# Graph block on one core: the joined stage's preamble interleaved with its first chunk, loads in another order

**Trace summary.** How to read it: one execution, slowest core, us unless ns; L and a number is a source line. 1 busy time by engine, 2 the same in 40 slices (tenths; PEclk the granted TensorE clock), 3 DMA queues, 4 the chain that set the end, 5 groups by cost and what they waited for, 6 DMA issues and landing times. The chain is left out here.

```text
span 4252.1 us, 76618 instructions
## 1 busy us (share of the span) xinstructions
PE 3328.4 (78%) x17378; PEld 2228.3 (52%) x17379; DVE 2888.3 (68%) x5751; ACT 2098.0 (49%) x4438; POOL 1846.7 (43%) x2019
## 2 busy tenths in 40 slices
PE   7883157878888787778863788888887199999998
PEld 5663135545555555555532555555554166666666
DVE  5678659989999999999983566766664133333333
ACT  4555458878877787778841232222221033333333
POOL 0000547767767677767732243434343022222222
PEclk9995569999999999999986898989988599999999
DMA  2223334444445454445664112121211612222221
GB/s 80 87 78 112 89 79 118 124 119 122 125 118 123 119 124 123 121 118 121 113 117 109 46 50 59 46 60 45 63 41 31 234 33 34 34 32 33 34 33 28
DMA packets 383501, 358.66 MB, mean 84 GB/s; under 512 B 169267, under 2 KB 342965, under 8 KB 382948
## 3 DMA queue, kind: packets, MB, share of 16 engines
q1 hardware_dynamic: 297524, 178.07, 16.8%
q0 software_dynamic: 68944, 161.55, 16.2%
q10 hardware_dynamic: 16704, 15.45, 1.3%
HBM read 281.34 MB, written 73.61 MB: 83 GB/s over the span
## 5 line engine op out<-in xcount | busy, mean ns | idle before, releaser
L782 POOL DMA_INDIRECT g_got<-t_table,g_idx x896 | 1010.2, 1127 | 265.9 <-issue 242.7
L926 PE MATMUL g_acc_ps<-g_got,g_sel 128*128 128x260 f32 x1792 | 478.8, 414 | 176.8 <-DVE g_got L1371 136.1
L1314 DVE TENSOR_TENSOR_SCAN m_h<-m_decay,m_state,m_drive 128x448 f32<-128x448 f32 x448 | 505.2, 1169 | 10.6 <-issue 3.5
L926 PEld LDWEIGHTS g_acc_ps<-g_got,g_sel 128*128 128x128 f32 x1792 | 357.7, 204 | 288.7 <-issue 227.1
L2397 PE MATMUL e_h_ps<-e_w,e_xT 128*128 x848 | 401.7, 597 | 29.9 <-SPq L2347 29.9
L2420 PE MATMUL e_y_ps<-e_w,e_hT 128*128 x1696 | 383.8, 379 | 0.8 <-DVE e_y L2538 0.8
L865 PE MATMUL m_y_ps<-m_hc,m_ident 128*128 128x448 f32 x896 | 380.5, 547 | 1.0 <-DVE m_hc L1322 1.0
L2420 PEld LDWEIGHTS e_y_ps<-e_w,e_hT 128*128 128x128 f32 x1696 | 314.0, 190 | 39.7 <-issue 1.4
L2367 POOL COPY e_at<-e_who 128x1 int32 (+1 forms) x106 | 19.4, 183 | 666.6 <-ACT e_wy L2470 661.9
L1061 ACT ACTIVATE m_decay<-m_dt,m_a_neg 128x448 f32<-128x448 f32 x448 | 273.3, 659 | 46.1 <-DMA g_target<-in_targets 16.9
L2538 DVE TENSOR_TENSOR e_y<-e_y_ps,e_b 128x256 f32<-128x256 f32 x106 | 45.0, 425 | 330.9 <-PE e_y_ps L2420 330.9
(11 more groups left out here) (447 smaller groups left out, 7227.7 us busy)
## 6 DMA issues: line engine op xcount, KB each, us to landing
g_target<-in_targets SPq DMA_DIRECT2D x448, 128.0 KB
e_w<-in_ffn_W SPq DMA_DIRECT2D x16, 1024.0 KB, 11.1
g_got<-t_table,g_idx POOLq DMA_INDIRECT x896
e_rows<-t_xd ACTq DMA_DIRECT2D x106, 130.0 KB, 2.1
g_idx<-in_edges SPq DMA_DIRECT2D x448, 2.0 KB
t_table<-p_tab SPq DMA_DIRECT2D x14, 462.0 KB, 4.5
p_x<-in_xT SPq DMA_DIRECT2D x14, 448.0 KB, 5.1
t_xnT<-p_xn SPq DMA_DIRECT2D x14, 448.0 KB, 2.6
```

The source lines that it names most:

```text
L782: nc.gpsimd.indirect_dma_start(out=got[:, q, m, :], out_offset=None, in_=t["table"], in_offset=bass.IndirectOffsetOnAxis(ap=idx[:, q, m, 0 ...
L926: last = nc.tensor.matmul(acc_ps[:, b, 0:D + HEADS], sel[:, s % 2, b * PAIR + m, :], got[:, q, b * PAIR + m, 0:D + HEADS], start=(m == 0), ...
L1314: nc.vector.tensor_tensor_scan(h_t[:, k, :], decay[s % 2][:, k, :], drive[:, k, :], state[:, k, s:s + 1], ALU.mult, ALU.add).then_inc(scan ...
```

**Starting point.**

| quantity | value |
|---|---|
| median of 3 runs | 4259.89 us (4258.86 to 4261.57) |
| profiled execution, its own time | 4253.78 us |
| its span in the trace | 4252.1 us |
| TensorE matmul busy | 3328.4 us (78%) |
| VectorE busy | 2888.3 us (68%) |
| ACT busy | 2098.0 us (49%) |
| GpSimd busy | 1846.7 us (43%) |
| mean granted TensorE clock | 0.901 |
| GpSimd gathers of the joined stage (L782) | 896, 1127 ns each |
| VectorE scans (L1314) | 448, 1169 ns each |

**Reference program.**

```python
# attention over edges sorted by tgt; NH = 4 heads
e = leaky_relu(s_src[src] + s_tgt[tgt], 0.2)
exp_e = exp(e - max(e))
denom = segment_sum(exp_e, tgt)
agg = segment_sum(proj[src] * attn[:, :, None], tgt)
...
# Mamba over x[perm]
xc, z = split(xs @ in_proj_w.T)
xc = silu(causal_conv(xc) + conv_b)
dbc = xc @ x_proj_w.T
dt = softplus(dbc[:, :16] @ dt_proj_w.T + dt_proj_b)
A = -exp(A_log)
h = exp(dt * A) * h + (dt * xc) * B        # one scan over time per state, 16 states
y = (h @ C + xc * D_param) * silu(z)
y = y @ out_proj_w.T
```

**Patch.** The weight of the work stays the same; its order changes. Sync issues the identity ahead of the scores, the rows and the weights ahead of the `below` constant, the pick matrix and `A_log`, and these get semaphores of their own. `tables()` of VectorE is cut into `bounds()`, `edges()`, `slots()` and `slot_table(c)`. The order on VectorE is now: bounds, scores, codes, edges, skip matrices, first convolution, slots, second convolution, slot tables, negated decay constants. On TensorE the small matmuls of tables and shift stand between the transposes and the in_proj and x_proj matmuls of the first chunk. ACT starts with the copies of the transposes; the copy of pick now stands behind `split_high`, the exponential of `A_log` behind `dt_in`. GpSimd and Sync wait for `START + TABLES + 8` in place of `START + TABLES`, that is for all the tables together with the shift. The semaphore declarations are left out of the diff.

```diff
--- before.py
+++ after.py
...
@@ -681,17 +681,19 @@
         def _(sp):
             with nc.allow_non_contiguous_dma(reason="one number per partition"):
                 sp.dma_start(last_i[:], a["dst"][:, EC - 1:EC]).then_inc(last_in, 16)
+            sp.dma_start(ident[:], a["ident"]).then_inc(ident_in, 16)
             sp.dma_start(score[:], t["table"].rearrange("(i p) f -> p i f", p=P)[:, :, D:ROW]).then_inc(score_in, 16)
-            sp.dma_start(below, a["below"]).then_inc(below_in, 16)
-            sp.dma_start(ident[:], a["ident"]).then_inc(below_in, 16)
             sp.dma_start(rows[:], t["xs"][0:CH, :].rearrange("(j p) f -> p j f", p=TT)).then_inc(rows_in, 16)
             loads = [(w_in[:], halves(a["in_projT"])), (w_dbc[:], halves(a["x_projT"])),
                      (w_dt[:], a["dt_projT"]), (w_out[:], halves(a["out_projT"])),
                      (vecs[:], halves(a["mamba_vecs"])), (a_log[:], halves(a["A_log"]))]
+            for dst, source in loads[:-1]:
+                sp.dma_start(dst, source).then_inc(w_ok, 16)
+            sp.dma_start(below, a["below"]).then_inc(below_in, 16)
             sp.dma_start(pick_f, a["pick"]).then_inc(pick_in, 16)
-            for dst, source in loads:
-                sp.dma_start(dst, source).then_inc(w_ok, 16)
-            sp.wait_ge(dve_set, START + TABLES)
+            for dst, source in loads[-1:]:
+                sp.dma_start(dst, source).then_inc(a_in, 16)
+            sp.wait_ge(dve_set, START + TABLES + 8)
 
             def chunk(g, c, first, final):
                 for s in range(STATES):
@@ -748,7 +750,7 @@
             nc.gpsimd.indirect_dma_start(out=dst_rows, out_offset=None, in_=a["dst"],
                                          in_offset=bass.IndirectOffsetOnAxis(ap=row_i[:, 0:1], axis=0)).then_inc(drows_in, 16)
             nc.gpsimd.memset(scratch[:, USED:], 0.0).then_inc(zeroed, 1)
-            pool.wait_ge(dve_set, START + TABLES)
+            pool.wait_ge(dve_set, START + TABLES + 8)
             pool.wait_ge(pick_ok, START + 1)
             nc.gpsimd.memset(scratch[:, 0:USED], 0.0).then_inc(zeroed, 1)
 
@@ -789,26 +791,37 @@
 
         @block.tensor
         def _(pe):
-            pe.wait_ge(below_in, START + 32)
-            pe.wait_ge(consts, START + 7)
-            pe.wait_ge(dve_set, START + 2)
-            nc.tensor.matmul(acc_ps[0:NT + 1, 0, 0:1], earlier, ones[0:EP, 0:1], start=True, stop=True).then_inc(pe_set, 1)
-            pe.wait_ge(dve_set, START + 5)
-            nc.tensor.matmul(acc_ps[0:NT, 1, 0:1], ident[0:NT + 1, 0:NT], edge_at[:, 1:2], start=True, stop=True)
-            nc.tensor.matmul(acc_ps[0:NT, 1, 1:2], ident[0:NT + 1, 1:NT + 1], edge_at[:, 1:2], start=True, stop=True).then_inc(pe_set, 1)
-            pe.wait_ge(dve_set, START + 10)
-            nc.tensor.matmul(acc_ps[0:NT, 0, 2:3], below[0:NT, 0:NT], first[:, 2:3], start=True, stop=True).then_inc(pe_set, 1)
-            for c in range(2):
+            def boundary():
+                pe.wait_ge(consts, START + 7)
+                pe.wait_ge(dve_set, START + 2)
+                nc.tensor.matmul(acc_ps[0:NT + 1, 0, 0:1], earlier, ones[0:EP, 0:1], start=True, stop=True).then_inc(pe_set, 1)
+
+            def largest_score():
+                pe.wait_ge(dve_set, START + 4)
+                pe.wait_ge(ident_in, START + 16)
+                nc.tensor.transpose(acc_ps[0:8, 0, 0:P], top[:], ident[:]).then_inc(pe_set, 1)
+                pe.wait_ge(dve_set, START + 5)
+                nc.tensor.matmul(acc_ps[0:1, 1, 0:8], top8[:], ident[0:8, 0:8], start=True, stop=True).then_inc(pe_set, 1)
+
+            def spread_shift():
+                pe.wait_ge(dve_set, START + 10)
+                nc.tensor.matmul(acc_ps[:, 0, 0:1], ones[0:1, :], lift[:, 7:8], start=True, stop=True).then_inc(pe_set, 1)
+
+            def edge_bounds():
+                pe.wait_ge(dve_set, START + 13)
+                nc.tensor.matmul(acc_ps[0:NT, 1, 0:1], ident[0:NT + 1, 0:NT], edge_at[:, 1:2], start=True, stop=True)
+                nc.tensor.matmul(acc_ps[0:NT, 1, 1:2], ident[0:NT + 1, 1:NT + 1], edge_at[:, 1:2], start=True, stop=True).then_inc(pe_set, 1)
+
+            def slots_until():
+                pe.wait_ge(below_in, START + 16)
+                pe.wait_ge(dve_set, START + 18)
+                nc.tensor.matmul(acc_ps[0:NT, 0, 2:3], below[0:NT, 0:NT], first[:, 2:3], start=True, stop=True).then_inc(pe_set, 1)
+
+            def slot_table(c):
                 cols = slice(c * HS, (c + 1) * HS)
-                pe.wait_ge(dve_set, START + (15 if c == 0 else 17))
+                pe.wait_ge(dve_set, START + (23 if c == 0 else 25))
                 nc.tensor.matmul(acc_ps[0:1, 0, 0:HS], ones[0:NT, 0:1], at[:, cols], start=True, stop=True).then_inc(pe_set, 1)
                 nc.tensor.matmul(acc_ps[:, 1, 0:HS], tile_no, hot2[:, cols], start=True, stop=True).then_inc(pe_set, 1)
-            pe.wait_ge(dve_set, START + TABLES + 1)
-            nc.tensor.transpose(acc_ps[0:8, 0, 0:P], top[:], ident[:]).then_inc(pe_set, 1)
-            pe.wait_ge(dve_set, START + TABLES + 2)
-            nc.tensor.matmul(acc_ps[0:1, 1, 0:8], top8[:], ident[0:8, 0:8], start=True, stop=True).then_inc(pe_set, 1)
-            pe.wait_ge(dve_set, START + TABLES + 7)
-            nc.tensor.matmul(acc_ps[:, 0, 0:1], ones[0:1, :], lift[:, 7:8], start=True, stop=True).then_inc(pe_set, 1)
 
             def turn(g, p, outs=True):
 
@@ -961,12 +974,21 @@
                     elif not final:
                         spread_c(g + 1, 1 - c, 0)
 
-            pe.wait_ge(w_ok, START + 16 * 6)
+            boundary()
+            largest_score()
             for p in range(2):
                 turn(0, p, False)
-            for m in range(4):
-                in_proj(0, m)
+            spread_shift()
+            pe.wait_ge(w_ok, START + 16 * 5)
+            in_proj(0, 0)
+            in_proj(0, 1)
+            edge_bounds()
+            in_proj(0, 2)
+            slots_until()
+            in_proj(0, 3)
+            slot_table(0)
             x_proj(0, 0)
+            slot_table(1)
             for k in range(H2):
                 dt_proj(0, k)
             pe.wait_ge(pick_ok, START + 1)
@@ -1160,27 +1182,28 @@
                         if s == 13:
                             log_dt(g + 1)
 
-            act.wait_ge(pick_in, START + 16)
-            nc.scalar.activation(pick[:], pick_f, ACT.Copy).then_inc(pick_ok, 1)
-            act.wait_ge(w_ok, START + 16 * 6)
-            nc.scalar.activation(a_exp[:], a_log[:], ACT.Exp).then_inc(aexp_ok, 1)
-            act.wait_ge(aneg_ok, START + 1)
             act.wait_ge(state0, START + 2)
             for p in range(2):
                 turned(0, p)
             carry(0)
             for m in range(2):
                 conv_in(0, m)
+            act.wait_ge(w_ok, START + 16 * 5)
             for m in range(2):
                 gate(0, 0, m, False)
                 conv_out(0, 0, m, False)
             split_high(0, 0, False)
+            act.wait_ge(pick_in, START + 16)
+            nc.scalar.activation(pick[:], pick_f, ACT.Copy).then_inc(pick_ok, 1)
             for k in range(H2):
                 dt_in(0, k)
+            act.wait_ge(a_in, START + 16)
+            nc.scalar.activation(a_exp[:], a_log[:], ACT.Exp).then_inc(aexp_ok, 1)
             exp_dt(0)
             act.wait_ge(consts, START + 7)
             one_dt(0)
             log_dt(0)
+            act.wait_ge(aneg_ok, START + 1)
             act.wait_ge(dve_set, START + TABLES + 8)
             for s in range(3):
                 one_hot_waits(0, s)
@@ -1207,7 +1230,7 @@
                 ins.then_inc(dve_set, 1)
                 dve.wait_ge(dve_set, START + step[0])
 
-            def tables():
+            def bounds():
                 dve.wait_ge(last_in, START + 16)
                 dve.wait_ge(consts, START + 7)
                 set_up(nc.vector.tensor_copy(last_f[:], last_i[:]))
@@ -1216,17 +1239,21 @@
                 nc.vector.tensor_scalar(row_f[:], acc_ps[0:NT + 1, 0, 0:1], float(EP - 1), None, ALU.min).then_inc(code_ok, 1)
                 dve.wait_ge(code_ok, START + 1)
                 set_up(nc.vector.tensor_copy(row_i[:], row_f[:]))
+
+            def edges():
                 dve.wait_ge(drows_in, 16)
                 set_up(nc.vector.tensor_scalar(dst_less, dst_rows, bound_at[:], None, ALU.is_lt, ALU.add, accum_out=edge_at[:, 0:1]))
                 set_up(nc.vector.scalar_tensor_tensor(edge_at[:, 1:2], row_f[:], float(EC), edge_at[:, 0:1], ALU.mult, ALU.add))
-                dve.wait_ge(pe_set, START + 2)
+                dve.wait_ge(pe_set, START + 5)
                 set_up(nc.vector.tensor_copy(first[:, 0:2], acc_ps[0:NT, 1, 0:2]))
                 set_up(nc.vector.scalar_tensor_tensor(first[:, 1:2], first[:, 0:1], -1.0, first[:, 1:2], ALU.mult, ALU.add))
 
                 set_up(nc.vector.tensor_scalar(slots_i[:], first[:, 1:2], float(P * PAIR - 1), None, ALU.add))
```

(51 more changed lines are left out.)

**Outcome.** New time over old: 0.9962, so close to no change.

The changed kernel takes 4240.52 us (median of 6 runs, 4234.19 to 4244.46) against 4259.84 us before (median of 6 runs): ratio 0.9962, 95% interval 0.9949 to 0.9975. The span of the profiled execution fell from 4252.1 to 4235.3 us, that is by 16.8 us.

The account below looks back on a forecast made before the run. The prediction took a chain of latencies between ranking and the first scan step as the bound: 27 us gained less 12 given back makes 15, so 4260 - 15 = 4245 us, range 4236 to 4255 us.

Parts of the forecast that it names:

- That the stretch is a chain of latencies and a shift of its end moves the whole rest: Between ranking and first scan step: latencies, not busy engines; first drive near 587 us instead of 601.87, later steps move ahead.
- That ACT's 17.87 us wait was a wait for the negated decay constants: Before ACT's first transpose copy at 551.08 us: 17.87 us standing still for constants VectorE makes late, other inputs long there.
- The first in_proj near 526 us, 27 us earlier: TensorE's first in_proj, with rows and weights loaded ahead of the 1.5 MB pick table: near 526 us, 27 us earlier.
- 3.5 us given back to the slot tables between the two convolutions: VectorE's slot tables between its two convolutions and TensorE's table matmuls in its queue give back about 3.5 us.
- The pick copy on ACT's path to near 552 us: The 3.62 us pick copy, now behind split_high on ACT, ends near 552 us instead of 532.7.
- the clearing behind it: GpSimd's 5.65 us clearing of the scratch waits for pick copy and tables, starting near 552 us instead of 543.39.
- the gathers from near 558 us: GpSimd's gathers, behind its clearing of the scratch, start near 558 us instead of 549.35.
- No pause ahead of the fourth quad: GpSimd's gathers run without the 20.06 us pause from ACT's late distances; sixteen at about 1.27 us each.
- gathers done near 579 us, 15 us earlier: The sixteen gathers of the first four quads on GpSimd end near 579 us against 594.4 before, 15 us earlier.
- the risk was TensorE's clock in the expert stage: Final TensorE-bound stage: a lower clock grant costs a per cent of some 900 us and more, 4270 us; slower: 0.04.
- The sum, 27 - 12 = 15 us: Whole preamble: 27 us from the earlier first in_proj, less 12 us given back, leaves 15 us gained.
- the three terms named ahead of it: Give-backs in the preamble: slot tables and table matmuls about 3.5 us, pick copy 3.62 us, scratch clearing 5.65 us.

**Why the prediction was right, and where it was not.**

The main cause: the changed kernel starts its first scan step earlier, and all that follows is as long as before. The first drive is VectorE's product (dt * xc) * B that opens that step. From the issue of the stage's first load to the first drive it took 88.81 us before and 72.92 us after, 15.9 us less, and from the first drive to the end 3650.2 and 3649.7 us. The medians differ by 19.3 us, and by 13.1 us in a second set of runs of both kernels (ratios 0.9962 and 0.9975); the 15.9 us lie between.

Two parts make it up, and the runs price them. With everything changed but the loads in the old order the distance is 80.11 us: the load order is worth 7.2 us, the order of the engines' queues 88.81 - 80.11 = 8.7 us. With the loads alone changed, the transpose copy also came 7.2 us earlier; the first drive came 9.9 us earlier there, with 2.7 us from a granted clock that rose sooner.

- *That the stretch is a chain of latencies and a shift of its end moves the whole rest* (predicted: the first drive near 587 us, 15 us less): right. It started at 585.64 us, and from the first drive to the last it is 1599.3 us before and 1599.2 us after.
- *That ACT's 17.87 us wait was a wait for the negated decay constants, while all inputs had been there since the loads*: wrong. The copy's inputs are TensorE's transposes, and these ran only at 546.84 us, because they stood in TensorE's queue behind the slot tables and the shift matmul (rows below). With the wait for the constants moved away and nothing else, ACT waited 14.79 us for the transposes and only 3.7 us of the preamble were won. The profile names the releaser that came last; the one that came 3 us ahead of it was hidden. The sum did not suffer, as the change lifted both.

```profile
546.33 0.58 PE L811 MATMUL g_acc_ps<-g_lift,g_ones 1*128 1x1 f32 x2 [1.04 <-DVE g_lift L1258]
546.84 1.01 PE L822 MATMUL m_work_ps<-m_ident,m_rows 112*128 112x112 f32 x4
```

- *The first in_proj near 526 us, 27 us earlier*: right, 525.32 us against 553.34, 28.0 us. Its last input was the vectors' load. With the 1.5 MB pick table issued ahead of the weights again, TensorE waited for them 6.37 us instead of 1.02 and started 7.2 us later. The Trainium skill, page "DMA: Bandwidth & Descriptors", section "Two DMAs through the same engine are not ordered", says that within one queue of one DMA engine descriptors start in the order of issue. By that the weights wait behind the pick table; the traces agree: `w_in` took 12.2 us from issue to landing with the table ahead of it (the kernel before) and 5.8 us without (the changed kernel).
- *3.5 us given back to the slot tables between the two convolutions*: the sum was right, its parts were not. From the first in_proj to the copy of x_proj's result it is 18.55 us before and 22.02 us after, 3.5 us more. Of that 1.9 us come up to the second Silu, where VectorE's slot work stands ahead of the second convolution. The other 1.6 us are TensorE's clock: x_proj took 1.73 us before, at a granted clock near full speed, and 3.30 us after, at half. So nearly half of this term was the clock, where the prediction had only the slot tables and their matmuls.

The stretches of the two kernels around x_proj, before first (us, busy us and instructions of PE, PEld, DVE, ACT, POOL, then the granted clock, DMA share, GB/s):

```profile
568.00:576.00 8.00, 4.32 (x10) 1.22 (x8) 0.00 (x0) 3.23 (x6) 0.98 (x2) 0.93 0.14 37
```

```profile
542.00:549.00 7.00, 7.00 (x13) 2.23 (x12) 2.24 (x5) 2.87 (x5) 0.00 (x0) 0.50 0.00 0
```

- *The pick copy on ACT's path to near 552 us, the clearing behind it, the gathers from near 558 us*: right. The copy ended at 551.82, the clearing started at 551.94, the gathers at 557.90 us.
- *No pause ahead of the fourth quad (a quad is four gathers of 128 edges each, for one step), gathers done near 579 us, 15 us earlier*: right, 578.91 us. In the kernel before the fourth quad's indices were issued only after ACT's first distances; these now come at 561.72 us, while GpSimd is still at the first quad. The sixteen gathers took 21.0 us from the first start to the last end, 1.31 us each against 1.27 predicted. The kernel before (`g_away` holds the distances, `g_idx` the indices):

```profile
583.37 0.89 ACT L1086 ACTIVATE g_away<-g_target,g_slot_minus 128x256 bf16<-128x256 int32 x2
586.67 0.95 SPq L704 DMA_DIRECT2D g_idx<-in_edges  x2
```

- *That the risk was TensorE's clock in the expert stage (a per cent or more of its some 900 us, 4270 us)*: it did not come. Over the last 850 us the granted clock is 1.00 in both kernels (rows below, before first). The price was also wrong: one per cent of 900 us is 9 us, which neither eats the predicted 15 us nor gives 4270 us; that would take 25 us, 2.8%.

```profile
3400.00:4252.00 852.00, 839.44 (x3579) 580.37 (x3577) 320.26 (x933) 288.74 (x527) 206.68 (x318) 1.00 0.21 32
```

```profile
3384.00:4235.00 851.00, 838.55 (x3573) 579.74 (x3572) 319.88 (x933) 288.21 (x526) 206.18 (x318) 1.00 0.21 32
```

- *The sum, 27 - 12 = 15 us*: the 12 is not the sum of the three terms named ahead of it, which give 3.5 + 3.6 + 5.7 = 12.8 us; no working leads to it. The 15 us rest on the end of the gathers, 579 against 594.4 us, and that step held: 578.91 us.
- *The time, 4245 us*: 4.5 us above the measured median. The preamble's own sum missed by 0.9 us (15 against 15.9); the rest is within the scatter of the medians, which gave 19.3 and 13.1 us for the same pair of kernels.

What stays open: with the loads alone, or the whole order of the queues without the loads, the preamble is 9.9 and 8.7 us shorter, but the times were only 0.05% and 0.02% below before, and the profiled scans took 5 to 7 us longer. With both halves they did not, and neither did they with the queues of ACT and TensorE alone reordered, where the preamble was 10.3 us shorter and the time 0.21% below. No run here tells whether that is chance.

**What to carry to other kernels.**

A wait in the profile names the releaser that came last; ask, before you price its removal, when the other inputs were ready. Here the named one was worth 3.7 us out of 17.87. In a preamble of small dependent steps the order of each in-order queue, the loads' included, can be the cost, as here (8.7 and 7.2 us): put the work that a long chain starts from ahead of the work that waits for another engine, and a big load that is needed late behind small ones that are needed first.

When parts of a change are priced by single executions, compare distances between two marks inside the stage. They repeated to 0.2 us here (72.92 and 73.11 us), while whole times of one kernel scattered by more than 10 us. Look at the durations inside the stretch too: with the loads alone, 2.7 of the 9.9 us came from TensorE's clock and not from the change.

**What the runs showed of the hardware.**

VectorE's first cast to bf16 in the codes waits for GpSimd's clearing. Timelines of the kernel before and of the changed one:

```profile
543.39 5.65 POOL L753 MEMSET g_agg<- 128x6656 f32 x1 [16.20 <-DVE g_slot_tile L1246]
...
547.21 1.97 DVE L1266 CAST g_code<-g_score 128x196 bf16<-128x196 f32 x1
```

```profile
524.60 0.29 DVE L1294 CAST g_code<-g_score 128x196 bf16<-128x196 f32 x1
```

The cast of 196 columns took 1.97 us where it met the clearing, and ended 0.14 us behind its end; where it met none it took 0.29 us. It did so in every trace where the two met: 1.97, 1.97, 2.08 and 2.28 us. In the kernel before the small operations of VectorE that ran during the clearing took no longer (0.14 to 0.16 us, as those just ahead of it). The Trainium skill, page "SBUF — State Buffer", section "SBUF: two separate sides", has VectorE's two-port modes and GpSimd share one pair of ports by an exclusive lock held for a whole instruction. The traces agree in that the cast ended just behind the clearing; that it runs in such a mode no run here shows.

The moment at which TensorE's granted clock rose in the preamble differs from run to run: in the kernel before it rose behind the fourth in_proj (3.32 us for the fourth, 1.73 us for x_proj), with the loads alone changed behind the second, with the clearing on VectorE behind the first. The changed kernel itself did it both ways: in one execution TensorE stayed at the half level through x_proj, in the other the third and fourth in_proj took 1.74 us each and x_proj 3.30 us again. The Trainium skill, page "TensorE: Matmul & The Clock Gate", section "What's actually happening", says that the gate's window runs freely and so the moment depends on where the work falls in it. The rises here lie anywhere from behind the first in_proj to behind the fourth, and no run isolates why. What it is worth depends on who waits: 2.7 us of the preamble with the loads alone, 1.6 us at x_proj, and nothing between the two executions of the changed kernel (72.92 and 73.11 us), where VectorE's convolution was the last to be ready.
